# Layer 3's attention: maximum pieces in three places of a crowded step, reciprocals in quarters

**Trace summary.** How to read it: one execution, slowest core, us unless ns; L and a number is a source line. 1 busy time by engine, 2 the same in 40 slices (tenths; PEclk the granted TensorE clock), 3 DMA queues, 4 the chain that set the end, 5 groups by cost and what they waited for, 6 DMA issues and landing times. The chain is left out here.

```text
span 4240.3 us, 50066 instructions
## 1 busy us (share of the span) xinstructions
PE 3885.4 (92%) x19748; PEld 1630.5 (38%) x19748; DVE 2055.6 (48%) x3982; ACT 1317.7 (31%) x1887; POOL 324.5 (8%) x338
## 2 busy tenths in 40 slices
PE   7999999699996987999988499988899999999998
PEld 3444444344442223444466244432233333333333
DVE  6665530322114763333122366646666666677661
ACT  4456630111111552111022122213344444444442
POOL 1100000100002011222100322100000000000000
PEclk8999999899997998999999699989999999999999
DMA  6010000200001202100299433231021010000001
GB/s 254 9 52 20 19 34 13 106 15 5 10 15 35 35 12 84 38 22 16 99 343 346 158 113 107 90 98 46 24 54 46 24 39 17 24 23 18 24 2 40
DMA packets 132078, 268.19 MB, mean 63 GB/s; under 512 B 19716, under 2 KB 63108, under 8 KB 129632
## 3 DMA queue, kind: packets, MB, share of 16 engines
q1 hardware_dynamic: 108192, 216.16, 15.8%
q0 software_dynamic: 12288, 28.21, 2.2%
q10 hardware_dynamic: 11392, 20.98, 1.3%
HBM read 181.57 MB, written 89.06 MB: 64 GB/s over the span
## 5 line engine op out<-in xcount | busy, mean ns | idle before, releaser
L1140 DVE TENSOR_REDUCE part_max<-ps 128x1 f32<-128x512 f32 (+2 forms) x1600 | 898.1, 603 | 467.1 <-PE ps L1027 460.1
L1118 ACT ACTIVATE expT<-ps 128x1024 f32<-128x1024 f32 (+3 forms) x800 | 673.0, 893 | 930.0 <-PE ps L1065 802.4
L1027 PE MATMUL ps<-kst,qst 128*128 128x512 bf16 (+4 forms) x1600 | 476.7, 360 | 51.9 <-DVE part_max L1140 39.2
L1059 PE MATMUL ps<-qf,kf 32*128 32x512 f32 (+3 forms) x3200 | 411.2, 584 | 21.3 <-ACT expT L1118 17.9
L283 PE MATMUL ps<-xn,wf 128*128 128x512 f32 x832 | 361.9, 596 | 10.7 <-DVE wf L1479 10.7
L283 PE MATMUL ps<-xn_all,w_ring 128*128 128x512 f32 (+1 forms) x704 | 302.4, 592 | 2.8 <-PEq L496 2.8
L1079 PE MATMUL ps<-expT,ones 128*32 128x512 f32 (+3 forms) x2560 | 292.2, 528 | 0.0
L419 ACT ACTIVATE cand<-bit,table,step 128x256 f32<-128x256 int32 x528 | 265.7, 587 | 14.0 <-DVE bit L435 14.0
L283 PE MATMUL ps<-xn_all,wa 128*128 128x512 f32 x512 | 230.5, 612 | 29.0 <-DVE qg L598 19.1
L1027 PEld LDWEIGHTS ps<-kst,qst 128*128 128x128 bf16 (+1 forms) x1600 | 133.9, 99 | 312.7 <-DVE part_max L1140 232.5
L283 PEld LDWEIGHTS ps<-xn,wf 128*128 128x128 f32 x832 | 158.8, 192 | 208.2 <-issue 197.3
(11 more groups left out here) (260 smaller groups left out, 4271.8 us busy)
## 6 DMA issues: line engine op xcount, KB each, us to landing
w_exp<-in_L_we SPq DMA_DIRECT2D x64, 768.0 KB, 5.2
slots_x<-zero SPq DMA_DIRECT2D x4, 4096.0 KB, 26.7
xe<-slots_x SPq DMA_DIRECT2D x64, 256.0 KB, 7.7
slots_y<-ye ACTq DMA_DIRECT2D x64, 256.0 KB, 6.6
qst<-q_p SPq DMA_DIRECT2D x128, 128.0 KB, 3.0
q_p<-halves SPq DMA_DIRECT2D x36, 256.0 KB, 2.9
idx<-in_L_idx SPq DMA_DIRECT2D x66, 128.0 KB, 2.0
wf<-in_L_wq SPq DMA_DIRECT2D x3, 2816.0 KB, 15.4
```

What stands on the lines that cost most here:

```text
L1027: pe.matmul(k.ps[:, bank, 0:width], qst[0:K_M, b % 2, g, i * P:(i + 1) * P], kst[0:K_M, keys, 0 if quads[u].shared else g, c * TB:c * TB + ...
L1059: m = pe.matmul(k.ps[:, g, cols], kf[at:at + K_S, keys, j * P:(j + 1) * P], qf[at:at + K_S, slot, cols], start=not diagonal, stop=not whol ...
L1118: act.activation(expT[:, s % 2, heads, span(s)], k.ps[:, heads, span(s)], ACT.Exp, scale=scale).then_inc(exp_done.sem, 1)
L1140: dve.tensor_reduce(part_max[:, b % 2, TPB * g + i, c:c + 1], k.ps[:, bank, 0:width], X_AXIS, ALU.max).then_inc(max_emptied.sem, 1)
```

**Starting point.**

- time, median of 3 runs: 4244.41 us (4240.63 to 4251.92)
- time of the profiled execution: 4242.03 us
- its span: 4240.3 us
- mean granted TensorE clock: 0.964
- TensorE busy: 3885.4 us (92%)
- VectorE busy: 2055.6 us (48%)
- ScalarE busy: 1317.7 us (31%)
- layer 3's attention, first to last score: 2847 to 4173 us
- TensorE busy, 2896 to 2940 / 2940 to 3000 / 3000 to 3075: 36.49 of 44 / 51.43 of 60 / 66.66 of 75 us
- TensorE busy, 3075 to 3250 / 3250 to 4100: 168.59 of 175 / 830.96 of 850 us
- granted clock in these five stretches: 1.00, 1.00, 1.00, 0.99, 1.00

**Computes.**

```python
scores = jnp.einsum('bhqd,bhkd->bhqk', Q, K) / scale
scores = jnp.where(causal, scores, -jnp.inf)
attn = jax.nn.softmax(scores, axis=-1)
out = jnp.einsum('bhqk,bhkd->bhqd', attn, V)
...
att = jnp.einsum('bhqd,bkd->bhqk', q, k_shared) * (1.0 / math.sqrt(hd))
att = jax.nn.softmax(jnp.where(causal, att, -jnp.inf), axis=-1)
y = jnp.einsum('bhqk,bkd->bhqd', att, v_shared)
```

**Change tried.** In layer 3 (`whole`) a step with more than four items puts about a third of them ahead of the weighing, a third between its two groups of four matmuls, and the rest behind it. Steps of up to four items keep their order, as does layer 1. The reciprocal of a block's sums is taken in four quarters in place of two halves, so the multiply comes two steps later, and VectorE takes the parts that fall in one step in reverse order.

```diff
         n = min(NI - done, int(np.ceil(rate)))
-        per_step.append((done, done + (n + 1) // 2, done + n))
+        if whole and n > 4:
+            per_step.append((done, done + (n + 1) // 3, done + 2 * (n + 1) // 3, done + n))
+        else:
+            per_step.append((done, done + (n + 1) // 2, done + (n + 1) // 2, done + n))
...
-                def weigh(s):
+                def weigh(s, between=()):
...
                             stationary = k.ones[:, 0:32] if n == 1 else values(quads[u], g, j)
+                            if n == 1 and g == 0:
+                                for item in between:
+                                    max_item(item)
...
-                    begin, middle, end = per_step[s]
+                    begin, middle, late, end = per_step[s]
                     for n in range(begin, middle):
                         max_item(n)
                     if s > 0:
-                        weigh(s - 1)
-                    for n in range(middle, end):
+                        weigh(s - 1, range(middle, late))
+                    for n in range(late if s > 0 else middle, end):
                         max_item(n)
...
-                    for part in range(finish.PARTS):
+                    for part in reversed(range(finish.PARTS)):
...
 class KeepHeads:
-    PARTS = 3
+    PARTS = 5
...
-        if part < 2:
-            cols = slice(TB // 2 * part, TB // 2 * (part + 1))
+        if part < 4:
+            cols = slice(TB // 4 * part, TB // 4 * (part + 1))
...
-        dve.wait_ge(self.inverted.sem, 2 * b + 2)
+        dve.wait_ge(self.inverted.sem, 4 * b + 4)
```

**After the run.** The kernel now needs 0.66% less time.

| | before | after |
|---|---|---|
| time, median of 4 runs each | 4246.32 us (4240.63 to 4251.92) | 4219.65 us (4213.81 to 4220.58) |
| ratio to before, 95% interval | | 0.9934 [0.9917, 0.9952] |
| profiled execution / its span | 4242.03 / 4240.3 us | 4219.83 / 4218.1 us |
| first 46 key steps of layer 3's attention | 244.39 us | 222.23 us |
| the other steps, up to the last score | 1079.76 us | 1076.82 us |

The kernel is 26.7 us faster by the medians, 28 us by the ratio, whose interval reaches from 20 to 35 us. The last two rows are taken from the start of one score (its matmul with `m_row`) to the start of a later one in each trace: 22.2 us are gained in the 46 steps with more than four items, 2.9 us in the 274 others. The spans of the two profiled executions differ by 22.2 us only, as what lies before the first score and behind the last took 2.9 us more in the changed one.

The account below looks back on a forecast made before the run. TensorE was taken to bound this attention, busy 831 of 850 us. Waits removed (-18 and -5), third place (+9) and reciprocals (-4) summed to -18 us, from 4244 to 4226 us, between 4213 and 4239.

Parts of the forecast that it names:

- Where it acts: Layer 3's attention: only the first 46 of 320 key steps want more than four pieces; the other 274 keep their TensorE order.
- The waits removed: TensorE's waits for VectorE's reduces: three quarters of 24 us between 2893 and 3075, 18 us, plus 5 us in steps ahead.
- The price of a third place: Breaking the weighing in the crowded steps costs 0.2 us a step, in 45 steps 9 us.
- The reciprocals: VectorE's reciprocals at 0.87 us in place of 1.74 hold up reduces less; 4 us gained from the late waits.
- The way to the slower side: Every half waits for a bank in the middle, 0.5 us in 45 steps; about 4250 us. Slower by over 0.3%: 0.04.

**Why the time came out faster than 4226 us.**

**The main cause.** The kernel took 4219.65 us and gained 28 us (ratio 0.9934 [0.9917, 0.9952]), and about 20 of them come from spacing the maximum pieces: with the third place alone, and the reciprocals as before, the kernel took 4221.99 us (ratio 0.9953 [0.9936, 0.9969]). TensorE fills two banks, and a third piece right behind waited 0.57 us for VectorE's reduce. Half a weighing between each pair hides the reduces. In the first 46 steps, those with more than four items (crowded steps), the listed waits for VectorE fell from 37.1 us in 74 times to 10.8 in 32 (8.8 in 30 in a trace of the same order that lacks no records). With nothing between the halves and two thirds of the pieces behind, the kernel took 4232.37 us, 12.7 more than the changed one (one run; the first 46 steps took 236.50 us against 222.23), so it is the break that does it, and not how many pieces stand ahead.

**Where it acts.** The prediction said: only in the first 46 of 320 steps. In the main right: by the traces 22.2 us were gained there, 2.9 in all others.

**The waits removed: the term that was mis-sized.** The prediction took three quarters of the 24.0 us listed between 2893 and 3075, 18 us, and 5 us from the steps ahead: 23 us. The runs show about 30. With the third place alone the 44 crowded steps from the third on became 20.8 us shorter (225.05 to 204.21), though the breaks cost them 44 x 0.2 = 8.8 us; 29.6 us of waiting had gone, about 1 us of it a fall of the clock in one step of the kernel before. There are two reasons. The list over all 46 steps held 37.1 us, and 26.0 of it went in that run (25 in the 44 steps), 3 more than was taken. And the list understates a wait: it is printed as idle time after the preceding matmul's modelled end. The five-item step shows it: its third piece started 0.90 us after the second (3040.42 to 3041.32 in the trace before), a piece behind a piece takes 0.23, so the delay was 0.67 us where 0.57 is printed. If each of the 43 waits that went was understated by that 0.1 us, this is another 4 us, an estimate from this one step.

**The price of a third place.** The prediction took 0.2 us a step, from the 0.97 and 0.32 us between rows where 0.88 and 0.22 were undisturbed (a piece behind a piece takes 0.23 in the trace), and 9 us in all. Right in size: with a third place in the 256 four-item steps too, the kernel took 4271.87 us, and these steps grew by 0.198 us each, net of 7.6 us fewer listed waits; without these it is about 0.23. The weighing uses quarters of the array's columns (128x32) and the pieces all of them. The Trainium skill, page "TensorEngine Tiling (Array Packing)", section "Key Properties", states that a change of the tiling mode, not of the tile alone, drains TensorE; the trace agrees in that the halves take 1.00 us between full-width pieces and 0.88 us where the next half follows. The two kinds of matmul differ in type as well (f32 and bf16), and no run varied widths or types, so the cause of the 0.2 us is argued and not shown.

**The reciprocals.** For taking them in quarters the prediction gave back 4 us, all of it in the late steps. With the reciprocals in quarters and the pieces in two places as before, the kernel took 4237.78 us (ratio 0.9982 [0.9973, 0.9992]), 7.6 us by the ratio: 3.4 us in the crowded steps, 2.9 in the others by the trace. The late share was fair, and the listed late waits for VectorE fell by 4.2 us (20.3 to 16.1). The crowded share had no term of its own; at most it was hidden in the "three quarters of the waits", although it belongs to this part of the change: behind a 1.74 us reciprocal the third piece waited 1.32 us, behind one of 0.94 us it waited 0.57. The 3.4 us hold two falls of the clock that work against each other, one in each trace; between the third place alone and both changes, at the full clock in both traces (1.00), the steps from the third to the 46th became 3.2 us shorter (204.21 to 200.97). The halved instruction takes 0.94 us and not 0.87.

**The way to the slower side** was that every half would wait for a bank in the middle, 0.5 us in each of 45 steps. In the changed kernel's five-item step the middle pair shows no wait. Such waits do occur, but in the trace of the kernel with a third place in the four-item steps too, which has the same order in the crowded steps and lacks no records, they are 15 in the 44 steps from the third on, 3.9 us in all, 8 of them in the steps of six and seven items.

By terms the forecast was -23 + 9 - 4 = -18 us. By the runs it was about -30 + 9 for the spacing and -7 for the reciprocals, -28, known to some 7 us by the interval of the ratio (against the 13 later runs of the kernel before, median 4244.04, the gain is 24.4 us). The direction and the mechanism were right; the waits removed were sized too small, and so were the reciprocals, by about 3 us, though their own interval (3 to 11 us by the ratio) still holds the 4.

**What to carry to other kernels.**

Where an engine fills n buffers for another, it is worth trying to let no more than n fills stand in a row, with so much other work behind them that a group of fills starts no sooner than n drains after the last group (here 1.53 us from pair to pair, against 1.29 for two reduces). Price the break from rows where the kinds of work already alternate (0.2 us here, worth it against a 0.67 us wait, a loss of 51 us in 256 steps that had few waits). Cut a long instruction of the draining engine until one piece fits into the slack of the buffers. Read what a wait costs from start to start against the same pair undisturbed, since the printed idle time leaves part of it out.

**What the runs showed of the hardware.**

VectorE's reciprocal took 1.74 us for 256 columns and 0.94 us for 128: by the two, 6.25 ns a column and 0.14 us besides.

TensorE's granted clock fell at times after idle time, and this moves single steps by 1 to 2 us. In the kernel before, one step with a 1.81 us wait for a reduce behind a reciprocal was followed by a score at 0.54 of the full clock (the 2.4 GHz level and the 1.2 GHz one mixed): 2.09 us in place of 1.14. The score, and then the stretches up to it and with it (stretch, its length, TensorE busy, granted clock, DMA share, GB/s):

```profile
3081.50 2.09 PE L1059 MATMUL ps<-qf,kf 32*128 32x512 f32 x8
```

```profile
3076.47:3080.69 4.22, 2.28 (x33) 1.00 1.04 224
3080.69:3083.37 2.68, 2.68 (x15) 0.54 1.05 216
```

The same step took 4.92 us in the kernel with only the reciprocals in quarters, and 6.90 us before; 0.8 us of the difference is the shorter wait (1.01 against 1.81 us), most of the rest the clock. In the kernel with only the reciprocals in quarters another step lost: behind a wait of 1.03 us in it the clock fell (0.76 granted over the step), and it took 7.16 us against 4.87 before. Not every such wait was followed by a fall: in the kernel before, the step with a 1.32 us wait ran at the full clock (1.00). The two first steps ran at different clocks too: 10.60 + 8.74 us before (0.66 and 1.00 granted) and 11.34 + 9.91 after (0.50 and 0.76). Some 2 us in the changed kernel's trace therefore go the other way for a reason that the change did not make.
